# Reciprocal deviations by a power on GpSimd, the last half tile in two quarters, and new instruction orders

### What is the reference?

```python
def _layernorm(x, axis=-1, eps=1e-05):
    m = jnp.mean(x, axis=axis, keepdims=True)
    v = jnp.var(x, axis=axis, keepdims=True)
    return (x - m) / jnp.sqrt(v + eps)

def fake_quant(x, scale, zp):
    q = jnp.clip(jnp.round(x / s + z), 0.0, 255.0)
    return (q - z) * s
...
    q1 = fake_quant(x1, x1_scale, x1_zp)
    q2 = fake_quant(x2, x2_scale, x2_zp)
    return jnp.matmul(q1, q2)
...
    gate_logits = jnp.einsum('bsd,ed->bse', x, gate_w)
    weights, selected = jax.lax.top_k(gate_logits, K)
    weights = jax.nn.softmax(weights.astype(jnp.float32), axis=2).astype(x.dtype)
    result = jnp.einsum('bsd,od->bso', x, base_w) + base_b
    w_full = jnp.sum(jax.nn.one_hot(selected, E, dtype=x.dtype) * weights[..., None], axis=2)
    low = jnp.einsum('bsd,erd->ebsr', x, lora_A)
    lora_out = jnp.einsum('ebsr,eor,bse->bso', low, lora_B, w_full)
    return result + SCALING * lora_out
...
    x = x + _L0_xattn_ref(_layernorm(x), ctx_4096, ...)
    x = x + _L0_ffn_ref(_layernorm(x), gate_w, base_w, base_b, lora_A, lora_B)
```

### Which lines change?

Each reciprocal deviation is now two small operations on GpSimd: the variance is scaled and shifted, and raised to the power of minus one half. ScalarE's logarithm and exponential (`first_guess`) and VectorE's three Newton operations are gone; for the first normalisation VectorE keeps the one operation that makes the shift (`x_shift`). Tile 7 is finished in three pieces of 512, 256 and 256 columns, the last in a bank that attention has left. The lists of all engines and of SyncE have a new order; the diff below is cut to the loads, the opening and the end.

```diff
...
+        LAST = TILES - 1
+        last_piece = [(ps_even[0], 0, HALF), (ps_even[1], HALF, HALF // 2), (ps_att[0], HALF + HALF // 2, HALF // 2)]
...
+            def store_last(p):
+                _bank, a, n = last_piece[p]
+                sp.wait_ge(out_ready, 2 * LAST + p + 1)
+                sp.dma_start(out_d[LAST][:, a:a + n], x_sb[:, LAST, a:a + n]).then_inc(stored, 16)
...
             load_first(0)
             load_first(1)
             load_context(0)
-            load_context(1)
             load_x(1)
-            load_context(2)
-            load_context(3)
+            for k in range(1, 6):
+                load_context(k)
             load_x(2)
-            for k in range(4, 7):
-                load_context(k)
+            load_context(6)
+            load_context(7)
             load_x(3)
-            load_context(7)
-            load_b()
+            load_w(0)
             load_ag()
-            for k in range(0, 5):
+            load_w(1)
+            load_context(8)
+            load_context(9)
+            for k in range(2, 6):
                 load_w(k)
-            load_context(8)
-            for k in range(5, 8):
-                load_w(k)
-            load_context(9)
             load_x(4)
             load_context(10)
             load_context(11)
+            load_w(6)
+            load_b()
+            load_w(7)
             load_x(5)
             load_context(12)
             load_x(6)
             load_x(7)
             load_context(13)
...
+            def x_scale(t):
+
+                pool.wait_ge(var_ready[0], t + 1)
+                chain(pool.tensor_scalar(r_v[:, 0, t:t + 1], mv[:, 0, t, 1:2], q_sq[:, 0:1], q_sq[:, 1:2],
+                                         ALU.mult, ALU.add))
+                pool.tensor_tensor(qa[:, t:t + 1], r_v[:, 0, t:t + 1], minus_half[:, :],
+                                   ALU.pow).then_inc(qa_ready, 1)
+
+            def rstd_x1(t):
+                pool.wait_ge(var_ready[1], t + 1)
+                chain(pool.tensor_scalar(r_v[:, 1, t:t + 1], mv[:, 1, t, 1:2], EPS, 1.0, ALU.add, ALU.mult))
+                pool.tensor_tensor(rstd[:, 1, t:t + 1], r_v[:, 1, t:t + 1], minus_half[:, :],
+                                   ALU.pow).then_inc(rstd_ready, 1)
...
             square_constants()
+            x_scale(0)
+            x_scale(1)
             scale_context(2)
             scale_context(5)
+            x_scale(2)
+            scale_product()
             quant_constants()
+            x_scale(3)
+            rstd_x1(0)
             add_zfix(2)
             add_zfix(3)
+            rstd_x1(1)
+            rstd_x1(2)
+            x_scale(4)
             add_bias(0)
             add_bias(2)
             add_bias(1)
+            rstd_x1(3)
...
-            def first_guess(ln, t):
-                act.wait_ge(var_ready[ln], t + 1)
-                if ln == 0:
-
-                    if t == 0:
-                        act.wait_ge(sq_ready, 1)
-                    act.activation(ln_v[:, ln, t:t + 1], mv[:, ln, t, 1:2], ACT.Ln,
-                                   bias=q_sq[:, 1:2], scale=q_sq[:, 0:1]).then_inc(logv_ready[ln], 1)
-                else:
-                    act.activation(ln_v[:, ln, t:t + 1], mv[:, ln, t, 1:2], ACT.Ln,
-                                   bias=eps[:, :]).then_inc(logv_ready[ln], 1)
-                act.wait_ge(logv_ready[ln], t + 1)
-                act.activation(r0[:, ln, t:t + 1], ln_v[:, ln, t:t + 1], ACT.Exp,
-                               scale=-0.5).then_inc(r0_ready[ln], 1)
...
-            def sharpen(ln, t):
-
-                g = r0[:, ln, t:t + 1]
-                dve.wait_ge(r0_ready[ln], t + 1)
-                chain(dve.tensor_scalar(r_v[:, ln, t:t + 1], mv[:, ln, t, 1:2], EPS, g, ALU.add, ALU.mult))
-                chain(dve.tensor_scalar(r_h[:, ln, t:t + 1], r_v[:, ln, t:t + 1], g, -0.5, ALU.mult, ALU.mult))
-                chain(dve.tensor_scalar(rstd[:, ln, t:t + 1], r_h[:, ln, t:t + 1], 1.5, g, ALU.add, ALU.mult))
-
-            def x_constants(t):
-
-                g = r0[:, 0, t:t + 1]
-                dve.wait_ge(r0_ready[0], t + 1)
-                chain(dve.tensor_scalar(r_v[:, 0, t:t + 1], mv[:, 0, t, 1:2], EPS, g, ALU.add, ALU.mult))
-                chain(dve.tensor_scalar(r_h[:, 0, t:t + 1], r_v[:, 0, t:t + 1], g, q_sq[:, 2:3], ALU.mult, ALU.mult))
-                chain(dve.tensor_scalar(qa[:, t:t + 1], r_h[:, 0, t:t + 1], 1.5, g, ALU.add, ALU.mult))
+            def x_shift(t):
+
+                dve.wait_ge(qa_ready, t + 1)
                 dve.scalar_tensor_tensor(out=qb[:, t:t + 1], in0=mv[:, 0, t, 0:1], scalar=qa[:, t:t + 1],
                                          in1=q_in[:, 1:2], op0=ALU.mult, op1=ALU.subtract,
                                          reverse1=True).then_inc(qb_ready, 1)
...
             def normalise_x1(t):
-                sharpen(1, t)
+                dve.wait_ge(rstd_ready, t + 1)
...
+            def finish_last(p):
+                bank, a, n = last_piece[p]
+                if p == 0:
+                    dve.wait_ge(bias_added[LAST], 16)
+                    dve.wait_ge(rowfix_ready, TILES)
+                    dve.wait_ge(ffn_half, TILES)
+                elif p == 1:
+                    dve.wait_ge(ffn_third, 1)
+                else:
+                    dve.wait_ge(ffn_done, TILES)
+                dve.scalar_tensor_tensor(out=x_sb[:, LAST, a:a + n], in0=bank[:, 0:n],
+                                         scalar=rowfix[:, LAST:LAST + 1], in1=x_sb[:, LAST, a:a + n],
+                                         op0=ALU.add, op1=ALU.add).then_inc(out_ready, 1)
...
-            byte_ones(0)
-            byte_ones(1)
             quant_reciprocals()
             variance(0, 0)
+            byte_ones(0)
+            x_shift(0)
+            quantise_x(0)
+            variance(0, 1)
+            cut_context(0)
+            byte_ones(1)
+            x_shift(1)
+            cut_context(1)
             byte_ones(2)
-            x_constants(0)
-            quantise_x(0)
-            cut_context(0)
-            variance(0, 1)
-            cut_context(1)
-            x_constants(1)
-            cut_context(2)
-            cut_context(3)
+            for k in range(2, 5):
+                cut_context(k)
             variance(0, 2)
-            cut_context(4)
-            x_constants(2)
             cut_context(5)
             cut_context(6)
-            variance(0, 3)
+            x_shift(2)
             byte_ones(3)
             cut_context(7)
-            x_constants(3)
+            variance(0, 3)
             add_attention(0)
...
-                    pe.wait_ge(r0_ready[0], 1)
+                    pe.wait_ge(var_ready[0], 1)
...
+            def base_last(p, k):
+                bank, a, n = last_piece[p]
+                if k == 0:
+                    pe.wait_ge(out_ready, 2 * (LAST - 1))
+                    if p == 2:
+                        pe.wait_ge(att_taken, 2 * TILES)
+                if k % 4 == 0:
+                    pe.wait_ge(ylo_ready, 2 * LAST + k // 4 + 1)
+                pe.matmul(bank[:, 0:n], rows_of(0, LAST, k), w_hi[:, k, a:a + n], start=(k == 0), stop=False)
+                pe.matmul(bank[:, 0:n], rows_of(0, LAST, k), w_lo[:, k, a:a + n], start=False, stop=False)
+                pe.matmul(bank[:, 0:n], rows_of(1, LAST, k), w_hi[:, k, a:a + n], start=False, stop=False)
+
+            def lora_last(p):
+                bank, a, n = last_piece[p]
+                pe.wait_ge(ltlo_ready, TILES)
+                pe.matmul(bank[:, 0:n], lt_hi[:, :], b_hi[:, a:a + n], start=False, stop=False)
+                pe.matmul(bank[:, 0:n], lt_hi[:, :], b_lo[:, a:a + n], start=False, stop=False)
+                ins = pe.matmul(bank[:, 0:n], lt_lo[:, :], b_hi[:, a:a + n], start=False, stop=True)
+                ins.then_inc((ffn_half, ffn_third, ffn_done)[p], 1)
...
             keep_warm(1)
+            keep_warm(2)
             column_sums_first(0)
-            keep_warm(2)
             attention(0, 0)
+            attention(0, 1)
             column_sums_first(1)
-            attention(0, 1)
+            transpose_c1(1)
+            column_sums_first(2)
             attention(0, 2)
-            column_sums_first(2)
             attention(0, 3)
-            transpose_c1(1)
+            for k in range(0, 4):
+                attention(1, k)
+            attention(0, 4)
             column_sums_first(3)
             column_sums_first(4)
-            attention(0, 4)
-            for k in range(0, 3):
-                attention(1, k)
+            attention(1, 4)
+            column_sums_first(5)
             attention(0, 5)
-            column_sums_first(5)
-            transpose_c1(2)
+            attention(0, 6)
             column_sums_first(6)
-            attention(1, 3)
-            attention(0, 6)
             column_sums_first(7)
             attention(0, 7)
...
+            base(6, 4)
+            for k in range(5, 8):
```

(278 more changed lines are left out.)

203 lines of the change are left out of this document (79 added, 124 removed).

### What did one profiled run look like?

The page is one execution under the profiler, slowest core; times in us unless marked ns, Lnnn a source line. Parts: engine busy times, 40 slices in busy tenths (PEclk is TensorE's granted clock), DMA queues, the critical chain, the costliest instruction groups (busy, mean ns, idle before and its releaser), DMA issues.

```text
span 168.9 us, 2344 instructions
## 1 busy us (share of the span) xinstructions
PE 159.1 (94%) x801; PEld 119.6 (71%) x801; DVE 119.2 (71%) x290; ACT 91.2 (54%) x140; POOL 18.4 (11%) x40
## 2 busy tenths in 40 slices
PE   5787999999699999999999999999999999999992
PEld 1243435698588888878888767877888888888881
DVE  4887899996699989998799777964388171540212
ACT  3479999758931556804547687437729536000000
POOL 3132222002003000002200230004004000000000
PEclk9999999999999999999999999999999999999999
DMA  4999999999999923303480999994994992300033
GB/s 106 389 417 409 411 408 377 272 339 387 287 349 297 194 95 66 124 0 63 92 157 20 154 192 161 284 247 75 208 157 82 177 276 87 120 8 0 2 124 124
DMA packets 22187, 32.69 MB, mean 193 GB/s; under 512 B 13856, under 2 KB 13856, under 8 KB 22176
## 3 DMA queue, kind: packets, MB, share of 16 engines
q1 hardware_dynamic: 20016, 25.20, 46.2%
q0 software_dynamic: 2016, 7.34, 23.8%
q10 hardware_dynamic: 144, 0.00, 0.0%
HBM read 22.05 MB, written 4.19 MB: 155 GB/s over the span
## 4 chain that ended last, share of the span: by engine, by line
PE 72%; DMA 18%; SPq 4%; ACT 2%; issue 1%; DVE 1%; ACTq 0%
PE ps_even L1051 26%; PE ps_odd L1051 21%; DMA w_raw<-in_w_t 13%; PE ps_att L996 8%; DMA ring<-in_ctx 5%; PE ps_g L1032 5%; PE ps_g L1035 2%; SPq L250 1%; PE ps_t L977 1%; PE ps_even L1094 1%; PE ps_odd L1094 1%; PE ps_even L1093 1%; PE ps_even L1092 1%; PE ps_odd L1093 1%; PE ps_odd L1092 1%
## 5 line engine op out<-in xcount | busy, mean ns | idle before, releaser
L1051 PE MATMUL ps_even<-w_hi,yt 128*128 128x512 f32 x128 | 38.0, 395 | 0.0
L1051 PE MATMUL ps_odd<-w_hi,yt 128*128 128x512 f32 x128 | 37.4, 403 | 0.0
L1051 PEld LDWEIGHTS ps_odd<-w_hi,yt 128*128 128x128 f32 x128 | 24.0, 188 | 5.9 <-issue 0.2
L996 PE MATMUL ps_att<-c,c1t 128*128 128x512 f16 x96 | 27.4, 382 | 0.3 <-DVE c L705 0.3
L1051 PEld LDWEIGHTS ps_even<-w_hi,yt 128*128 128x128 f32 x128 | 23.4, 188 | 4.8
L1032 PE MATMUL ps_g<-ag,yt 128*128 128x272 f32 x64 | 20.8, 364 | 1.6 <-DVE yt L743 1.6
L1051 PE MATMUL ps_even<-w_lo,yt 128*128 128x512 f32 x64 | 20.6, 392 | 0.0
L1051 PE MATMUL ps_odd<-w_lo,yt 128*128 128x512 f32 x64 | 19.9, 394 | 0.0
L1032 PEld LDWEIGHTS ps_g<-ag,yt 128*128 128x128 f32 x64 | 12.1, 189 | 4.6 <-issue 2.0
L435 ACT ACTIVATE qc<-ring,q_in,q_rec 128x1024 uint16<-128x1024 f32 x11 | 13.4, 1234 | 2.1 <-DVE c L705 1.4
L1051 PEld LDWEIGHTS ps_even<-w_lo,yt 128*128 128x128 f32 x64 | 11.9, 188 | 2.6
(11 more groups left out here) (112 smaller groups left out, 257.6 us busy)
## 6 DMA issues: line engine op xcount, KB each, us to landing
ring<-in_ctx SPq DMA_DIRECT2D x12, 512.0 KB, 9.5
w_raw<-in_w_t SPq DMA_DIRECT2D x8, 512.0 KB, 16.1
x_sb<-in_base_b POOLq DMA_DIRECT2D x8, 512.0 KB, 7.7
out_x<-x_sb SPq DMA_DIRECT2D x16, 256.0 KB, 2.5
x_sb<-in_x SPq DMA_DIRECT2D x7, 512.0 KB, 8.6
x_sb<-zfix POOLq DMA_DIRECT2D x6, 512.0 KB, 6.6
x_sb<-in_ctx SPq DMA_DIRECT2D x4, 512.0 KB, 6.8
ag_raw<-in_ag_t SPq DMA_DIRECT2D x1, 544.0 KB, 14.1
```

The costliest lines, as they stand in the source:

```text
L996: ins = pe.matmul(att_bank(t)[h][:, :], c1t[:, t % 4, k, :], c2[:, k, h * HALF:(h + 1) * HALF], start=(k == 0), stop=(k == CT - 1))
L1051: pe.matmul(ffn_bank[t % 2][h][:, :], rows_of(part, t, k), w[:, k, h * HALF:(h + 1) * HALF], start=start, stop=False)
```

### What were the times without the change?

| | before |
|---|---|
| time, median of three runs | 171.46 us |
| the profiled execution's own time | 171.14 us |
| its span in the trace | 168.9 us |
| TensorE (PE) busy | 159.1 us, 94% of the span, 801 matmuls |
| VectorE (DVE) busy | 119.2 us, 71%, 290 instructions |
| ScalarE (ACT) busy | 91.2 us, 54%, 140 instructions |
| GpSimd (POOL) busy | 18.4 us, 11%, 40 instructions |
| granted TensorE clock over the span | 0.999 of full speed |
| moved by DMA | 32.69 MB, mean 193 GB/s |

### Did it help?

Run time went down by 0.91%.

| | before | after |
|---|---|---|
| time, median | 171.41 us (4 runs) | 169.75 us (4 runs, 169.51 to 170.22) |
| span of the profiled execution | 168.9 us | 167.8 us |
| first transposes of tile 0 on TensorE | 9.09 us | 8.68 us |
| TensorE waits named from there to 46 us | 0.31 + 0.75 + 1.62 us | 1.15 + 0.63 + 0.56 us |
| start of VectorE's last addition | 165.76 us | 165.01 us |

The ratio is 0.9909, 95% interval 0.988 to 0.9938: the kernel became 1.7 us faster. The two traced executions lie a little closer, 171.14 and 169.86 us. The 1.1 us between their spans lie in three places: the start (0.41 us), the opening's waits (0.34 us less by the named ones) and the end (0.35 us). Single executions, of the kernel before above all, ran at a granted clock of 0.99 of full speed over the span and took mostly some 2 us longer; the medians and ranges of the experiments leave them out.

What follows compares the result with a forecast made beforehand. TensorE was taken to bound the kernel nearly everywhere, so only start, opening's waits and end could pay: 171.46 - 0.7 - 1.5 - 0.4 = 168.9 us, with 8 chances in 10 between 166.6 and 171.4.

Steps and rivals of the forecast that it cites:

- its largest term: The opening's waits: 1.5 us to be given back of the 2.4 us that TensorE waited there.
- What bounds the kernel: TensorE nearly everywhere, full behind the opening with VectorE close behind; only start, opening's waits and end can pay.
- The start: Before the first transposes: scaling, power and shift on GpSimd in about 1.1 us instead of 1.8, starting 0.7 us earlier.
- The opening: TensorE waits of 0.75 and 1.62 us, both on VectorE: less VectorE work and earlier loads give back 1.5 us.
- VectorE's load: In the opening VectorE loses some 0.7 us of Newton operations per tile, which was to shorten TensorE's waits on it.
- The end: Last addition falls from 0.75 to 0.4 us and the last store halves: 0.4 us together; nothing counted for 54 short matmuls.
- ScalarE's freed time: Time ScalarE gains was held to be off the path, so nothing was counted for it.
- The way to slower: Weight blocks behind tile 4's load come late, TensorE waits some 4 us before 50 us: 173 us; slower overall: 0.16.

### Why was the prediction right in its range and partly wrong in its reasons?

The main cause of the gain is one wait: TensorE's 1.62 us at 44.43 us, for tile 1's rows to be split, is gone. It is the largest entry of the trace's sum: 2.68 us of named opening waits went and 2.34 us of new ones came, and the start and the end gained 0.41 and 0.35 us. TensorE has no slack behind the opening (20.00 us busy in the 20 us from 60 us on), so such a wait counts in full. Removing it in the old kernel by nothing but one more wait in GpSimd's list, which held two accumulating transfers back from 24.10 and 25.47 us to 30.08 us, brought 1.7 us: 169.46 us (169.19 to 169.90) against 171.14 (171.00 to 171.66). That is as much as the whole change gained.

In the changed kernel the new lists remove the wait: ScalarE splits tile 1 behind six weight blocks and a row sum instead of behind eight, a row sum and a context block. That the wait stays away with the two transfers early again was measured (169.95 us), and also without the power, where other waits made the time 173.67 us. The lists with neither, that is early transfers and the old arithmetic, were not run. The power by itself, in the old lists and with the two transfers at their old time, gained nothing (171.17 us against 171.14): against its earlier start (8.60 us) stood a new wait of 1.46 us for a context block that GpSimd scaled later, and the wait for tile 1's split was still there.

- *The time.* 168.9 us was forecast, between 166.6 and 171.4; 169.75 us was measured. Direction and range held, the gain was 1.7 instead of 2.5 us. That it came so near is partly luck, as the reason of its largest term failed.
- *What bounds the kernel.* The forecast was that TensorE is full behind the opening and only the start, the opening's waits and the end can pay. This held, with the figure above.
- *The start* was to gain 0.7 us, with scaling, power and shift in about 1.1 us, if a power costs no more than a product, about 0.26 us. The mechanism was right, and two sizes were off. The power took 0.57 us and the scaling 0.34, so that the three took 1.25 us. And they began 0.17 us later than the logarithm had (6.53 against 6.36 us). The start gained 0.41 us (9.09 to 8.68).
- *The opening* was to gain 1.5 us because VectorE loses its Newton operations and context and gate weights come earlier. Both waits it counted on (0.75 and 1.62 us) did go, but the reason of VectorE's load failed. With the power in the old lists and the two transfers at their old time, ScalarE and VectorE were relieved of the same work, and the wait was 2.0 us. The step that went wrong was to take VectorE, the engine named as releaser, for the cause: VectorE itself had waited 2.64 us for ScalarE, whose list stood behind late weight blocks, and those landed late because two accumulating DMAs of GpSimd ran among them (284 and 279 GB/s moved instead of 410).
- *The opening's new waits* were not foreseen: 1.15, 0.63 and 0.56 us, so that the named waits gained 0.34 us in all and not 1.5. The largest comes of the new load order that was to help: context block 1 now comes later than before, behind tile 1's `x`, and ScalarE waits for it ahead of work that tile 0 needs. That these waits are what is missing to the forecast is read from the trace; no run took one of them away.
- *The end* was to gain 0.4 us, with nothing counted for 54 matmuls of 256 columns in place of 27 of 512. Behind the start of the last addition 0.35 us were gained (3.14 to 2.79 us). The short matmuls followed one another by 0.119 us and the long ones by 0.229, by which I estimate a cost of 54 x 0.119 - 27 x 0.229 = 0.25 us. It was not seen: with the last tile put back to halves, TensorE reached the last addition 0.10 us earlier, but had been 0.14 us ahead already at 126 us, and the traced span was 0.3 us longer. The times of the two (170.05 and 169.75 us) do not resolve this.
- *ScalarE's freed time* was held to be off the path. This was borne out by the same run of 171.17 us: ScalarE was freed there, and TensorE's wait for its split stayed at 2.0 us.
- *The way to slower* was that the load of tile 4, which waits for GpSimd's additions, holds back the two weight blocks behind it and TensorE waits some 4 us for weights. It did hold them back: ScalarE waited 2.01 and 1.50 us for them and split them at 45.27 and 47.84 us. TensorE's new list asks for them only from about 48 us on, and it did not wait. The condition came true and cost nothing.

### What carries over to other kernels?

The engine that a wait names is only the last link: follow its own idle time back, here from VectorE to ScalarE's list, to late weights, to two transfers, before crediting a change that makes the named engine faster. One added wait for those two transfers was worth as much as new arithmetic, new orders and a new end together (1.7 us each). When an edit of arithmetic sits in an in-order list that also issues DMAs, it moves those DMAs; run it once with their issue time restored, or it is credited with what the transfers did (here 169.95 us with the transfers moved along, 171.17 us with them back). And an added short step on an otherwise idle engine is not free where a needed block stands behind it: with the power alone in the old lists, GpSimd scaled context block 2 behind it, and TensorE waited 1.47 us for that block.

### What did the runs show of the hardware?

- Two accumulating DMAs of 512 KB each, issued by GpSimd while all 16 DMA engines were busy loading, took the moved rate from 410 to about 280 GB/s for 8 us, with the DMA share still at 1.06 and 1.05. Held back by about 6 us, they left the first half of that stretch at 410 and took the second to 317. The Trainium skill, "DMA: Bandwidth & Descriptors", in the section "Rules for kernel authors", says that an accumulating DMA reads its destination and writes it later; that the extra reads are the cost was not measured here, only that the rate falls while the transfers run.
- A power of 128x1 on GpSimd took 0.55 to 0.57 us in most places of the changed kernel (13 of 16), a scaling of the variance 0.18 to 0.40 us (14 of 16).
- The same small GpSimd operation took six times as long at some places (timeline of the changed kernel, two places of GpSimd's scaling of the second variance, and VectorE's operation beside the first):

```profile
27.09 1.11 POOL L383 TENSOR_SCALAR r_v<-mv 128x1 f32<-128x1 f32 x1 [3.19 <-DVE mv L670]
35.08 0.19 POOL L383 TENSOR_SCALAR r_v<-mv 128x1 f32<-128x1 f32 x1 [4.25 <-DVE mv L670]
26.91 1.24 DVE L760 TENSOR_TENSOR ag<-ag_raw,ag 128x1088 fp32r<-128x1088 f32 x1
```

  The slow one ends at 28.20 us, 0.05 us after VectorE's subtraction of two SBUF tiles (28.15). The Trainium skill, "SBUF — State Buffer", in the section "SBUF: two separate sides", describes a port pair that VectorE and GpSimd lock for a whole instruction, also against a VectorE operation with two SBUF inputs; the trace agrees, with 1.11 us there and 0.19 us where no such operation ran.
